# Attention starts, query products, maxima and output bias rearranged in a two-layer attention and expert kernel

### Which function is being tuned?

```python
x = x + tanh(g_xattn[0]) * xattn0(layernorm(x), ctx)      # 16 heads of 8, softmax, out @ Wo.T + bo
x = x + tanh(g_ffn[0])   * moe0(layernorm(x))             # 8 experts, top 2, 128 -> 512 -> 128, gelu
x = x + tanh(g_xattn[1]) * xattn1(layernorm(x), ctx, ctx, itok_x, itok_ctx, mask)
x = x + tanh(g_ffn[1])   * moe1(layernorm(x))             # same shapes as moe0
# xattn1: scores + bias -slope[h] * (query_pos - key_pos), masked,
#         attn = e / (1 + sum(e)), no bias on the output
```

### What does the change do?

Constants and DMA order: the ring has 6 fills per step, and the turned maxima go to columns 320 to 447 of score banks 0 and 1. SyncE loads the key weights of layer 1 ahead of x, the other weights after the first x, and takes over from ScalarE the clearing of xd, the mask and the positions, which come behind the first spread of queries. Start of layer 0: the norm of batch 0 takes its seed from ScalarE (Ln, Exp) and one Newton round instead of three, both key products come first, the value product of layer 1 comes behind the first scores, the first query product is cut in two halves of 256 tokens, and GpSimd copies the selectors ahead of its norms, which it makes batch by batch. Steps: the query products of batches 2 and 3 move from the head of steps 2 and 4 into steps 1 and 3, with their transposes in steps 0 and 2. The output bias (with its router part, 136 columns) is no longer a float32 row of one partition but three bf16 rows that VectorE splits and three DMAs place. Layer 1: combine of batch 2 moves into the attention, that of batch 3 to GpSimd with ScalarE's scaling; the norms of layer 1 are made by VectorE and ScalarE, none by GpSimd. End of the attention: the next to last ranking comes ahead of the last division. The diff, cut to its core:

```diff
-FILLS = 2 * NC3 + 1
+FILLS = 2 * NC3
...
+        box3 = sb("box3", [3, YW], BF16)
+        one3 = sb("one3", [3, P], BF16)
...
+        boxs = sb("boxs", [1, 2, YW])
+        boxp = sb("boxp", [1, 3, YW], BF16)
...
+
+        def spare(first, count, at, n):
+            return PS[:, 512 * first:512 * (first + count)].rearrange("p (b c) -> p b c", b=count)[:, :, at:at + n]
+
+        turned = spare(0, 2, SPARE, P)
...
+            sp.dma_start(aw[:, 1, 1, :], attnw[:, 1, 1, :]).then_inc(sem("wk_in"), 16)
...
-            sp.dma_start(aw[:, 1], attnw[:, 1]).then_inc(sem("aw_in1"), 16)
+            sp.dma_start(rw[:, :, :], router).then_inc(sem("rw_in"), 16)
+            sp.dma_start(aw[:, 1, 2:4, :], attnw[:, 1, 2:4, :]).then_inc(sem("aw_in1"), 16)
+            sp.dma_start(aw[:, 1, 0, :], attnw[:, 1, 0, :]).then_inc(sem("aw_in1"), 16)
             for b in range(1, B):
                 load_x(b)
-            sp.dma_start(rw[:, :, :], router).then_inc(sem("rw_in"), 16)
+            sp.dma_start(selin, selects).then_inc(sem("sel_in"), 16)
             sp.dma_start(wox[:, :, 0:D], wo).then_inc(sem("wo_in"), 16)
-            sp.dma_start(selin, selects).then_inc(sem("sel_in"), 16)
...
-                sp.wait_ge(sem(f"qlo_ready{l}"), q_done(l, b))
+                sp.wait_ge(sem(f"qhi_ready{l}"), q_done(l, b))
 
                 if b >= 2:
                     sp.wait_ge(sem("t_ps"), 2 * NC3 * UNITS * l + 2 * 2 * NC3 * (b - 1))
                 elif l:
                     sp.wait_ge(sem("t_ps"), UNITS * 2 * NC3)
-                for g in range(G):
-                    for part, src in enumerate((qhi, qhi, qlo)):
+                for part, src in enumerate((qhi, qhi, qlo)):
+                    if part == 2:
+                        sp.wait_ge(sem(f"qlo_ready{l}"), q_done(l, b))
+                    for g in range(G):
                         sp.dma_start(qaug[32 * part:32 * part + 32, b % 2, g, :].bitcast(F32),
...
+            spread_q(0, 1)
+            sp.wait_ge(sem("boxp_ready"), 1)
+            for r in range(3):
+                sp.dma_start(box3[r:r + 1, :], boxp[0:1, r, :]).then_inc(sem("box3_in"), 16)
+            sp.wait_ge(sem("zero_ready"), 2)
+            sp.dma_start(xd[0:E * REGION, :].rearrange("(e r) d -> r e d", e=E)[0:P, :, :],
+                         zeros[:, :].unsqueeze(1).to_broadcast([P, E, ROW])).then_inc(sem("xd_clear"), 16)
+            sp.dma_start(xd[E * REGION:E * REGION + PADROWS, :].rearrange("(p r) d -> p r d", r=E),
+                         zeros[:, :].unsqueeze(1).to_broadcast([P, E, ROW])).then_inc(sem("xd_clear"), 16)
+            sp.dma_start(mski, mask.rearrange("(t p) k -> p t k", p=P)).then_inc(sem("mask_in"), 16)
+            sp.dma_start(posi, posq.to_broadcast([32, B * Q])).then_inc(sem("qpos_in"), 16)
             spread_v(1)
-            spread_q(0, 1)
...
-                    spread_q(0, 3)
                     sp.wait_ge(sem("kbias_ready"), 1)
-                    sp.wait_ge(sem("kconst_ready"), G)
                     for h in range(H):
                         g, j = divmod(h, JH)
+                        if j == 0:
+                            sp.wait_ge(sem("kconst_ready"), g + 1)
+                        if h == 2 * JH:
+                            spread_q(0, 3)
                         for r, src in enumerate((kph, kpl)):
                             dst = kheads[96 + r:97 + r, 1, B * g:B * g + B, j, :].bitcast(F32)
                             sp.dma_start(dst, src[h:h + 1, :].bitcast(F32).rearrange("p (b k) -> p b k", b=B))\
                               .then_inc(sem("kbias_in"), 16)
+
+                    sp.wait_ge(sem("kbias_in"), 16 * 2 * H)
+                    sp.dma_start(widei, maskT).then_inc(sem("maskT_in"), 16)
...
-            pool.memset(qaug[96:128, :, :, :].bitcast(F32), 0.0).then_inc(sem("rows_zero"), 1)
+            pool.wait_ge(sem("norm_own"), 1)
+            pool.memset(NM[0:96, :].bitcast(F32), 0.0).then_inc(sem("rows_zero"), 1)
             pool.wait_ge(sem("rows_zero"), 2)
-            pool.memset(NM[0:96, :].bitcast(F32), 0.0).then_inc(sem("rows_zero"), 1)
+            pool.wait_ge(sem("kaug_ready"), 1)
+            pool.memset(qaug[96:128, 1, :, :].bitcast(F32), 0.0).then_inc(sem("rows_zero"), 1)
             pool.wait_ge(sem("rows_zero"), 3)
+            pool.memset(onesb[:, :], 1.0).then_inc(sem("ones_ready"), 1)
+            pool.memset(one3[:, :], 1.0).then_inc(sem("one_ready"), 1)
...
+            pool.wait_ge(sem("sel_in"), 16)
+            pool.tensor_copy(sel[:, :, :].rearrange("p g c -> p (g c)"), selin).then_inc(sem("sel_ready"), 1)
...
-            pool.wait_ge(sem("norm_own"), 1)
-            finish_norm(TPB, NT - TPB, "xn_pool")
-            apart("xn_pool", B - 1)
-
-            pool.wait_ge(sem("sel_in"), 16)
-            pool.tensor_copy(sel[:, :, :].rearrange("p g c -> p (g c)"), selin).then_inc(sem("sel_ready"), 1)
+            for b in range(1, B):
+                finish_norm(TPB * b, TPB, "xn_pool")
+                apart("xn_pool", b)
...
-                if l:
-
-                    pool.wait_ge(sem("xd_in0"), 16 * PAIRS)
-                    finish_norm(TPB, TPB, "xn_pool")
-                    apart("xn_pool", B)
-                    finish_norm(2 * TPB, NT - 2 * TPB, "xn_pool")
-                    apart("xn_pool", 2 * (B - 1))
-
...
+
+                if l == 0:
+                    pool.wait_ge(sem("y_weighted0"), B)
+                    own = slice(TPB * (B - 1), NT)
+                    link(pool.tensor_tensor(X[:, own, :], X[:, own, :], Yin[:, 0, own, :], ALU.add))
+                    pool.tensor_tensor(X[:, own, :], X[:, own, :], Yin[:, 1, own, :], ALU.add).then_inc(sem("x_pool"), 1)
...
+            act.wait_ge(sem("wk_in"), 16)
+            triple(1, 1)
...
-            act.dma_start(xd[0:E * REGION, :].rearrange("(e r) d -> r e d", e=E)[0:P, :, :],
-                          zeros[:, :].unsqueeze(1).to_broadcast([P, E, ROW])).then_inc(sem("xd_clear"), 16)
-            act.dma_start(xd[E * REGION:E * REGION + PADROWS, :].rearrange("(p r) d -> p r d", r=E),
-                          zeros[:, :].unsqueeze(1).to_broadcast([P, E, ROW])).then_inc(sem("xd_clear"), 16)
-            act.dma_start(mski, mask.rearrange("(t p) k -> p t k", p=P)).then_inc(sem("mask_in"), 16)
+            for g in range(G):
+                act.activation(qaug[96:128, 0, g, :], zeros[96:128, 0:1].to_broadcast([32, Q]), ACT.Copy)\
+                   .then_inc(sem("q_zero"), 1)
...
-                act.activation(NM[96:128, W2Q * u:W2Q * u + W2Q], bank(4 + FILLS * u % 2)[96:128, 0:W2Q], ACT.Copy)\
-                   .then_inc(sem("ring"), 1)
+                act.activation(NM[96:128, W2Q * u:W2Q * u + W2Q].rearrange("p (i q) -> p i q", i=2), turned[96:128],
+                               ACT.Copy).then_inc(sem("nm_ready"), 1)
...
+
+            def first_seed(i, t0, n):
+
+                act.wait_ge(sem("fvar"), i + 1)
+                y, var = rstd[:, 0, t0:t0 + n], rstd[:, 1, t0:t0 + n]
+                act.activation(y, var, ACT.Ln, scale=-2.0).then_inc(sem("flog"), 1)
+                act.wait_ge(sem("flog"), i + 1)
+                act.activation(y, y, ACT.Exp, scale=-0.5).then_inc(sem("fseed"), 1)
+
+            def first_rows(i, t0, n, signal):
+
+                act.wait_ge(sem("fscale"), i + 1)
+                for t in range(t0, t0 + n):
+                    last = act.activation(XR[:, t, 0, 0:D], X[:, t, :], ACT.Identity, bias=rstd[:, 2, t:t + 1],
+                                          scale=rstd[:, 0, t:t + 1])
+                last.then_inc(sem(signal), 1)
...
                 if l == 0:
+                    first_seed(0, 0, TPB)
                     k_high(0)
-                xnT_copy(l, 0)
-                if l == 0:
+                    v_copy(0)
+                    k_high(1)
+                    xnT_copy(0, 0)
                     act.wait_ge(sem("kl_ready"), 1)
                     for j in (2, 3):
                         k_heads(act, 0, j).then_inc(sem("kaug_a"), 1)
-                    v_copy(0)
+                    q_high_first(0, 0)
+                    router_copies(0)
+                    q_high_first(0, 1)
+                    act.wait_ge(sem("aw_in1"), 32)
+                    triple(1, 0)
                     v_copy(1)
-                    act.wait_ge(sem("aw_in1"), 16)
-                    triple(1, 1)
-                for half in range(1 + l):
-                    q_high_first(l, half)
+                else:
+                    xnT_copy(1, 0)
+                    first_seed(2, TPB, TPB)
+                    q_high_first(1, 0)
+                    first_rows(2, TPB, TPB, "xn_pool")
+                    q_high_first(1, 1)
+                    xnT_copy(1, 1)
+                maxima(l, 0)
                 if l == 0:
-                    k_high(1)
-                    triple(1, 0)
-                maxima(l, 0)
+                    router_copies(1)
                 for u in range(UNITS):
```

(270 more changed lines are left out.)

134 lines of the change are left out of this document (80 added, 54 removed).

### What did one profiled run look like?

One profiled execution on the slowest core, in us unless ns is written; L12 is line 12 of the kernel. 1 busy time (PEld: TensorE's weight loads), 2 busy tenths in 40 slices (PEclk: granted clock), 3 DMA queues, 4 the chain that ended last, 5 costly groups with the idle time before them and its releaser, 6 DMA issues.

```text
span 513.7 us, 10438 instructions
## 1 busy us (share of the span) xinstructions
PE 377.1 (73%) x3114; PEld 306.9 (60%) x3114; DVE 315.6 (61%) x1112; ACT 184.7 (36%) x347; POOL 186.8 (36%) x223
## 2 busy tenths in 40 slices
PE   3565689899860979999907869898992199989850
PEld 2234556576640869888804656665761198989750
DVE  4671456657746447888638366676677266656535
ACT  3323446644422226432323224443453133223213
POOL 9165002223244135555411233322226234444440
PEclk9576889999985789999956789999996599999985
DMA  9930203030504476777465020413001457676708
GB/s 176 208 24 1 63 1 79 21 80 30 191 28 142 130 229 188 218 213 230 138 197 179 1 61 1 104 31 95 21 24 41 144 159 237 187 228 197 235 17 241
DMA packets 60088, 61.54 MB, mean 120 GB/s; under 512 B 19500, under 2 KB 44226, under 8 KB 59618
## 3 DMA queue, kind: packets, MB, share of 16 engines
q1 hardware_dynamic: 50832, 50.00, 35.3%
q0 software_dynamic: 4544, 8.44, 4.7%
q10 hardware_dynamic: 4658, 2.44, 3.0%
HBM read 44.97 MB, written 11.71 MB: 110 GB/s over the span
## 4 chain that ended last, share of the span: by engine, by line
PE 41%; SPq 18%; DMA 12%; DVE 9%; ACT 9%; issue 9%; POOL 1%; POOLq 0%; DVEq 0%; ACTq 0%
SPq L402 7%; PE PS L929 6%; PE PS L1091 5%; PE PS L910 4%; PE PS L1101 4%; PE PS L912 4%; SPq L410 4%; PE PS L872 4%; DMA arenaA<-in_w1b 3%; SPq L417 3%; SPq L371 3%; PE PS L996 2%; PE PS L839 2%; ACT XR L673 2%; DMA aw<-in_attnw 2%
## 5 line engine op out<-in xcount | busy, mean ns | idle before, releaser
L572 POOL DMA_INDIRECT yd<-arenaB,sidx x78 | 80.2, 1028 | 112.6 <-DVE arenaB L1463 104.5
L537 POOL DMA_INDIRECT xd<-XR,dest x64 | 62.3, 974 | 142.9 <-ACT XR L673 128.0
L1091 PE MATMUL PS<-arenaB,arenaA 128*128 128x128 f32 x624 | 88.4, 287 | 12.9 <-DMA arenaA<-in_w1b 9.5
L767 ACT ACTIVATE arenaB<-arenaB 128x512 f32<-128x512 f32 x78 | 49.0, 630 | 128.4 <-DVE arenaB L1448 123.3
L1091 PEld LDWEIGHTS PS<-arenaB,arenaA 128*128 128x128 f32 x624 | 79.9, 200 | 17.5 <-DVE arenaB L1441 9.7
L1448 DVE TENSOR_TENSOR arenaB<-PS,arenaA 128x512 f32<-128x512 f32 x78 | 53.9, 691 | 50.0 <-PE PS L1091 49.3
L1101 PE MATMUL PS<-W,arenaB 128*128 x624 | 84.1, 279 | 0.3 <-issue 0.2
L1205 DVE TENSOR_REDUCE mx<-PS 128x8 f32<-128x616 f32 x64 | 50.1, 798 | 54.8 <-PE PS L872 29.6
L1101 PEld LDWEIGHTS PS<-W,arenaB 128*128 128x128 f32 x624 | 76.5, 194 | 1.0 <-issue 0.7
L910 PE MATMUL PS<-qaug,kaug 128*103 128x256 f32 x192 | 60.0, 335 | 8.7 <-issue 5.3
L912 PE MATMUL PS<-NM,sel 128*103 128x256 f32 x192 | 52.9, 298 | 0.0
(11 more groups left out here) (167 smaller groups left out, 563.8 us busy)
## 6 DMA issues: line engine op xcount, KB each, us to landing
arenaA<-in_w1b SPq DMA_DIRECT2D x78, 322.0 KB, 3.3
arenaA<-xd SPq DMA_DIRECT2D x78, 64.5 KB, 2.9
qaug<-arenaA SPq DMA_DIRECT2D x72, 64.0 KB
W<-in_w SPq DMA_DIRECT2D x2, 2048.0 KB, 9.1
arenaA<-yd SPq DMA_DIRECT2D x16, 256.0 KB, 4.8
yd<-arenaB,sidx POOLq DMA_INDIRECT x78, 3.7
xd<-zeros ACTq DMA_DIRECT2D x2, 516.0 KB, 10.9
X<-in_x SPq DMA_DIRECT2D x4, 256.0 KB, 13.4
```

Source lines behind the costliest of these rows:

```text
L537: pool.indirect_dma_start(xd, bass.IndirectOffsetOnAxis(ap=dest[:, t, k:k + 1], axis=0), XR[:, t, k, :], None).then_inc(sem(f"xd_in{l}"), 16)
L572: pool.indirect_dma_start(yd[l], bass.IndirectOffsetOnAxis(ap=sidx[:, s:s + 1], axis=0), Yb[:, s % 4, :], None, bounds_check=TOPK * B * Q - 1,
L767: act.activation(ge[:, s % 4, :], hb[:, s % 2, :], ACT.Gelu_apprx_tanh)\
L1091: last = pe.matmul(bank(2 + s % 2)[:, P * n:P * n + P], WS[:, s % WRING, P * n:P * n + P], XT[:, s % 2, :], start=True, stop=True)
```

### How long did it take before?

| what | before |
|---|---|
| time, median of 3 runs | 510.62 us (509.57 to 511.87) |
| the profiled execution's own time | 515.51 us |
| its span in the profile | 513.7 us |
| mean granted TensorE clock | 0.862 of full speed |
| busy: TensorE matmul | 377.1 us (73%) |
| busy: VectorE | 315.6 us (61%) |
| busy: ScalarE | 184.7 us (36%) |
| busy: GpSimd | 186.8 us (36%) |
| chain that ended last: PE | 41% |
| chain: SyncE's queue | 18% |
| chain: DMA / VectorE / ScalarE / issue | 12% / 9% / 9% / 9% |

### Did it help?

Faster: a run takes 8.0% less time than it did.

| | before | changed |
|---|---|---|
| time, median of 4 runs each | 511.25 us (509.57 to 514.01) | 470.17 us (468.46 to 473.50) |
| ratio to before, 95% interval | | 0.920 (0.913 to 0.927) |
| span of the profiled execution | 513.7 us | 466.9 us |
| mean granted TensorE clock | 0.862 | 0.91 |
| busy TensorE matmul / VectorE / ScalarE / GpSimd | 377.1 / 315.6 / 184.7 / 186.8 us | 353.9 / 310.5 / 193.9 / 177.2 us |

What follows compares the result with a forecast made beforehand. The prediction took TensorE to bound the attention steps, and a chain of norm, query product, copies and maxima their starts. Its terms summed to 26 us, cut to 22 for fixed queues, giving 489 us, range 476 to 500.

Steps and rivals of the forecast that it cites:

- 3 us for the spread queries: Layer 1: of 6.9 us of waits for spread queries, 3 us go because the query product comes earlier.
- half of 3.5 us for the transposed x: Both attentions: waits for transposed x ahead of the query products, 5.1 us, mostly end, worth 3.5 us.
- a share of 2 us for ring and ranking: Attentions: the ring without maxima and the earlier ranking give perhaps 2 us.
- the discount: Start of layer 0: 9 us counted of 13, some taken back by second key product and new ScalarE copies.
- The first query product: Start of layer 0: 5.92 us for 512 columns; half of it, with halved copies, takes off about 5 us.
- The wait for layer 1's weights: Start of layer 0: TensorE stands 7.60 us for them; norm done near 17 us, so about 2.5 us go.
- The float32 bias row: Attention steps: 0.43 us twice a step; three bf16 rows take a fifth, saving 0.7 us by 8 steps, 5 us.
- The start of layer 1: First maxima wait 6.55 us behind both query product halves; one half and the shorter norm save about 3.5 us.
- the last cut, from 26 to 22 us: Whole sum: one fixed queue per engine loses some of the 26 us, so 22 are counted.
- The other side: Norms moved off GpSimd, TensorE waits and SyncE's later clearing delaying spread queries: ends at 514 us; chance of slower 0.03.

### Why was the prediction wrong?

The forecast was 489 us, 476 to 500; the kernel took 470.2 us against 511.3. The direction and the places were right (the two attentions, hardly anything in the experts), the size was not: 22 us were counted, 41 came. Between the two traces the seven steps of layer 1 gave some 11 us more than their terms, and the start of layer 0 some 8 us more.

**The main cause of the outcome.** TensorE no longer stands still at the starts of the two attentions and around the query products, and with the waits went the half clock behind them. In the traces 16.9 us of the 46.8 between the spans lie ahead of layer 0's second turned maxima and 17.1 us in the steps of layer 1. Four runs carry it for a part of the 41 us. With the query products of batches 2 and 3 alone put back at the heads of their steps, the changed kernel took 7.2 us more (477.7 against 470.6). With the selectors alone copied ahead of GpSimd's norms, the kernel before took 5 to 7 us less (509.2 against 514.3, ratio 0.986). With unread products filling the waits of the kernel before, and every wait kept, it took 5.8 us less (ratio 0.989, 0.984 to 0.993). With the last two together it took 502.7 against 514.3 (ratio 0.985). And two traces of the changed kernel itself differ by 5.3 us in one step of layer 0 with only 1.5 us more of a wait: where the wait was 2.0 us the clock stayed at 1.00, where it was 3.5 us it was at 0.50 for 8 us behind it.

**The step that failed: the clock had no term.** The sum took each wait at its own length. The trace of before showed more: TensorE waited 3.9 us for spread queries at 302 us, the granted clock fell from 1.00 to 0.50 in the wait, and the 3.8 us of products behind it, up to 310 us, still ran at half. The same stands behind the wait for the selectors (0.50 up to 46 us) and the first maxima of layer 1 (0.50 from about 286 to 292 us). Filling such waits with products gave 5.8 us by the times and 10 us by its trace. In the seven steps of layer 1 TensorE became idle for 8.3 us less, and busy for 8.9 us less with 761 instead of 779 products; for the second figure the forecast had nothing. By an estimate from the granted clocks of the first, second and sixth of these steps (0.75, 0.79 and 0.89 over 13.5, 16.1 and 14.9 us before), some 17 us of them ran at half, about 12 us of it work, which makes about 6 of the 8.9 us. The Trainium skill, page TensorE: Matmul & The Clock Gate, section HAM oscillation, tells of a kernel whose DMA waits throttle TensorE so that each next tile starts cold; by that rule a wait has to be priced with the work behind it, and the trace agrees, with the fall in the 3.9 us wait and 3.8 us of work at half clock behind it.

**Waits left out or halved.** For layer 1's steps the forecast had 3 us for the spread queries, half of 3.5 us for the transposed x, and a share of 2 us for ring and ranking, about 6 us in all; they became 17.1 us shorter. The wait for spread queries was 3.9 us in layer 1 and 3.0 us in layer 0, not the other way round. Two waits of 1.29 and 2.40 us stood in the list of the kernel before as "issue" and were not counted:

```profile
PE PS L872 <- issue: 3.7, 2, 2.4
```

They were for the queries' positions, a DMA that SyncE issued behind the 12 spreads of a batch (at 327.70 and 353.07 us, each just behind 7.5 to 8.4 us of issuing). In the changed kernel both are gone, and it is the order on SyncE's queue that removed them, positions ahead of the spreads: with the query products put back and that order kept, only 0.2 us of waits for queries came back in layer 1. And a wait that looks small was worth more than its length: with the query products put back, waits grew by 3.0 us in layer 1 and its seven steps by 5.0 us.

**Start of layer 0: the discount was wrong.** The single terms came to 13 us and were cut to 9, for a second key product and more copies on ScalarE. Measured, the first turned maxima come 9.2 us earlier (37.5 to 28.3 us) and the step behind them is 7.6 us shorter (18.1 to 10.5 us), with the 5.3 us wait for the selectors gone. The second key product ended before the norm of batch 0 did, in time in which TensorE had nothing else. The first query product was mis-sized too: 5.92 us were halved to 3, but they were at half clock, and the half of 256 columns took 1.94 us at full. The wait for layer 1's weights was taken at 2.5 us: put back in the changed kernel, together with the clearing of the scatter space on ScalarE's queue, it moved the first flipped product by 2.4 us, but the end by only 1.1 us; in its trace the delay goes where the changed kernel waits for the spread queries, which that clearing no longer held up. What the weights alone are worth at the end was not run.

**Too much was counted in two places.** The float32 bias row was taken at 5 us, 0.7 us a step, on the guess that three bf16 rows cost a fifth of it; with it put back the changed kernel took 2.3 us more, with overlapping ranges. The three rows took 0.15 us where the one took 0.43, a third, and the last two steps of layer 0 gave 0.5 to 0.6 us each. The sum does not show in the steps before, which have other waits; that these swallow it is a reading, not shown. The start of layer 1 was taken at 3.5 us. From the last row written back by experts 0 to the first turned maxima it became 0.6 us shorter, 27.8 to 27.2 us. The forecast took off half of the 6.55 us of sixteen products; but twelve of them (4.58 us, with the granted clock at 0.50 and 0.61 from 246 to 250 us) still stand ahead of the first scores in TensorE's queue, and ScalarE now has eight scalings of batch 3 ahead of the copy of the transposed x:

```profile
242.88 0.38 ACT L862 ACTIVATE arenaA<-arenaA,wk 128x128 f32<-128x128 f32 x1
...
245.21 0.57 ACT L661 ACTIVATE xnT<-PS 128x512 f32<-128x512 f32 x1
```

TensorE's transposes ended at 242.97 us, and it waited 2.96 us for this copy (timeline of the changed kernel). That is the loss by fixed queues that the last cut, from 26 to 22 us, stood for; it was real here and smaller than what the sum left out.

**The other side.** The feared delay of the spread queries by SyncE's clearing exists: the changed kernel's fourth step of layer 0 takes 14.9 or 20.2 us with a wait of 2.0 or 3.5 us for them, against 13.4 us in the kernel before. With the clearing back on ScalarE's queue that wait was gone and the step took 12.8 us. The delay costs a few microseconds and does not turn the sign.

**Open.** The ring without the maxima is worth 1 to 8 us; its times and its trace differ. The 3.5 us less between the last scatter of layer 0 and layer 1's first maxima lie mostly in the experts (97.2 to 94.4 us), which the change does not touch; no run isolates them. Of the 17 us in the start of layer 0, the selectors and the clock account for 7.5 us (second turned maxima at 48.1 instead of 55.6 us in the kernel before with both); the remaining 9 us, the shorter norm, the halved product and the maxima that wait for it, were only read from the traces. Added up by their medians, and as if nothing overlapped, the runs account for some 26 us of the 41 (11.7 for the selectors and the clock, 7.2 for the query products, 4 for the ring, 2.3 for the bias, 1.1 for the weights and the clearing), and for 22 us if the selectors and the clock are taken by their ratio; the rest is not isolated.

### What carries over to other kernels?

Price a wait of TensorE with the work behind it: read the granted clock in pieces of 2 us around every wait, and count the products that ran at the lower level. Look for the copy or load that everything needs and that stands behind long work in a fixed queue; moving it (here two lines on GpSimd) gave 5 to 7 us. Read unexplained rows of the wait list ("issue") back to the DMA queue: what is issued last of a group is what the engine waits for.

### What did the runs show of the hardware?

Two VectorE operations on four elements per partition took 3.06 and 1.83 us, where their like takes 0.17 us. Timeline of the kernel before:

```profile
8.36 3.51 POOL L513 MEMSET qaug<- 32x4096 f32 x1
...
8.83 3.06 DVE L1158 TENSOR_SCALAR misc<-misc 128x4 f32<-128x4 f32 x1
11.92 1.81 POOL L515 MEMSET NM<- 96x2048 f32 x1
11.93 1.83 DVE L1159 TENSOR_SCALAR misc<-misc 128x4 int32<-128x4 int32 x1
13.79 0.17 DVE L1160 TENSOR_SCALAR misc<-misc 128x4 f32<-128x4 f32 x1
```

Each ends with GpSimd's memset (11.87 and 13.73 us). The Trainium skill, page SBUF — State Buffer, section SBUF: two separate sides, calls the port pair that GpSimd shares with VectorE (for VectorE's operations in a 2-port mode or with two inputs in SBUF) an exclusive lock: whichever starts first has it for its whole instruction, and the other blocks. The rows agree in time, with GpSimd's memset ahead each time (8.36 and 8.83, 11.92 and 11.93 us); in which mode VectorE ran no row shows. In the changed kernel, where one of these memsets comes behind the norm of batch 0 and the other is half on ScalarE and half behind the norm, the first norm is done at 13.05 instead of 17.09 us; its shorter Newton part is in this too. No run isolates what the lock cost the whole kernel.

The clock also fell without one long wait: with the query products put back, two waits of 0.57 and 0.78 us with short work between them stood ahead of a query product of 2.04 instead of 1.10 us, at a granted clock of 0.70 from 286 to 289 us.
